# Attention and quantised linear layer on one core: another order of loads and projections ahead of the loop, and of output products behind it

## The chip, the cores and the metric

One Trainium2 chip, one of its cores. The metric is the device time of one execution in microseconds (us). Five engines run their own instruction queues and meet only through semaphores: TensorE (PE; its weight loads are shown apart as PEld), VectorE (DVE), ScalarE (ACT), GpSimd (POOL) and SyncE (SP, which here only starts transfers). Matrix products land in PSUM, eight banks of 128 partitions by 512 fp32 each.

## The reference

Eight batches of 512 tokens with 128 features. Cut to what matters:

```python
# 16 heads of 64, two null keys per head, causal, alibi bias
x  = x + layernorm(attn(layernorm(x)))
x  = x + layernorm(ffn(layernorm(x)))

# attn
xn = layernorm(x) * norm_g + norm_b
q  = l2norm(heads(xn @ Wq)) * q_scale
k, v = split(x @ Wkv)                  # of the input itself, not of xn
k  = l2norm(concat(null_k, heads(k))) * k_scale
v  = concat(null_v, heads(v))
out = softmax(mask(8 * q @ k.T - slope * distance)) @ v
return merge(out) @ Wout

# ffn: 6-bit blocks of 32 (a scale each) for input and weight
return quantise(x) @ quantise(weight).T + bias
```

## The kernel before

**Split numbers.** Products of q, k and v are made in three passes, high times high, high times low, low times high. So weights and features are split: ACT copies the high part, DVE subtracts to get the low one (`split_weights` and `low_weights`, `high_x` and `evacuate_x`, `high_q` and `split_q`, `high_k` and `split_k`).

**Loop.** Heads are taken in eight pairs, so a batch (`body`) has eight steps u. A step computes the scores of pair u in three pieces (`scores(c, u, 0..2)`, exponentials on ACT, causal masks and sums over key tiles on POOL), and, one step behind, the weighted values (`weigh`) and the row sums (`sums`) of pair u-1. It also projects q or k of two later pairs into token form (`project`, called `tok`), squares and reduces them (`squares`, `reduce_squares`, `roots`, `normalise`), and turns them back (`turn`, called `qT` and `kT`). Between these, tables fill in other work: `MIDDLE`, `LATE` and `END` give each step its value tiles (`v0` and `v1`, five key tiles each of 512 columns), the output product of the batch before (`y`), its quantised linear layer (`xd`, `f`) and the turned features of the next batch (`xT`). The first body (`first`) leaves out what has no batch before it, the last (`last`) what has none behind it.

**Banks.** Four banks (`ps_scores`) hold scores, one (`ps_heads`) weighted values, three (`ps_work`) everything else. Bank 0 (together with bank 1 for `tok`), 1 and 2 of `ps_work` are each used in a fixed order, written out in `bank_uses`, `USES_PRO` and `USES_TAIL`; `use_work` waits on TensorE until the use before has been read out (`work_evacuated`), `fetch` waits for the fill (`work_filled`).

**Prologue.** Before the first body, TensorE does in this order: wait for all eight constants (`consts_in`), sum the squares of the null keys, turn the first features twice, then project, normalise and turn the first three groups (`tok` 5, 6 and 7), each one through the same two banks, then two value tiles, then wait for the remaining loads. ACT and DVE follow with an order of their own. SP issues its loads in the order input, weight of k, weight of q, identity, ones, the six small vectors, weight of v, the late constants, output weight, input again; POOL issues the null keys and then `q_rows` and `k_rows`, the rows of the bias product.

**Tail.** After the last body, TensorE waits for the last exponentials (`exped`), because it then adds the output products of pairs 0 to 5 into the four banks of `ps_scores`; then come `weigh` and `sums` of pair 7, the products of pairs 6 and 7, and the linear layer. DVE reads y from `ps_scores`.

Lines to know: `project` L738, `scores` L758, `weigh` L780, `sums` L794, `value_tile` L806, PE's `prologue` L852, `body` L895, `tail` L914; DVE's `prologue` L1228; ACT's `prologue` L629; POOL's row loads L452 to L455; SP's loads L365 to L385.

Of the kernel before, what the change touches and what calls it, by code (L numbers as in the profile page):

```python
# [26 lines left out]
ALU = mybir.AluOpType  # L27
# [63 lines left out]
def bank_uses(first, last):  # L91
# [4 lines left out]
    for u in STEPS:  # L96
# [8 lines left out]
        if u > 0 or not first:  # L105
# [104 lines left out]
def layer(nc, ins, out):  # L210
# [4 lines left out]
    with ExitStack() as ctx:  # L215
# [73 lines left out]
        consts_in, late_in = sem("consts_in"), sem("late_in")  # L289
        weights_in = [sem(f"weights_in{i}") for i in range(3)]  # L290
        rows_in, wout_in = sem("rows_in"), sem("wout_in")
# [8 lines left out]
        root_ready = sem("root_ready")  # L300
        q_high, k_high = sem("q_high"), sem("k_high")
# [50 lines left out]
        N_CONST, N_LATE, N_ROWS = 8, 4, 6  # L352
# [5 lines left out]
        def _(sp):  # L358
# [79 lines left out]
        def _(pool):  # L438
# [57 lines left out]
            def search():  # L496
                pool.wait_ge(s_stored, S_ROUNDS * 32)
                pool.wait_ge(rows_in, 16 * N_ROWS)

# [34 lines left out]
        def _(act):  # L534
# [33 lines left out]
            def squares(c, u):  # L568
                act.wait_ge(work_filled[0], c.tok(u) + 1)
                act.activation(sq[:], ps_work[:, 0:2, :], ACT.Square).then_inc(squared, 1)  # L570
# [14 lines left out]
            def high_q(c, v):  # L585

                act.wait_ge(work_filled[TURN], c.n("qT", v) + 1)
                if not isinstance(c, Prologue):
                    act.wait_ge(scored, (c.pair(v) - 1) * 2 * NC)
                act.activation(q_hi[v % 2][:], ps_work[:, TURN, :], ACT.Copy, scale=qk_scale[:, 0:1]).then_inc(q_high, 1)  # L590

            def high_k(c, v):
                act.wait_ge(work_filled[TURN], c.n("kT", v) + 1)
                act.activation(k_hi[:, v % PAIRS, NNULL:NNULL + N], ps_work[:, TURN, :], ACT.Copy).then_inc(k_high, 1)
# [34 lines left out]
            def prologue(c):  # L629
                rstd_of(var_ready, 0, var, lnv, var_ln, rstd, rstd_ready)  # L630
                rstd_of(var_ready, 1, var, lnv, var_ln, rstd, rstd_ready)
                split_weights(0, w_k)
                split_weights(1, w_q)
                act.wait_ge(work_evacuated[1], c.w("null", 0)[0] + 1)
# [3 lines left out]
                act.wait_ge(cleared, 2)  # L638
                act.wait_ge(consts_in, 16 * N_CONST)
                high_x(c, 0)  # L640
                high_x(c, 1)
                squares(c, 5)
                roots(c, 5)
                high_k(c, PAIRS)
                squares(c, 6)
# [773 lines left out]
```

## Time and profile before

| | us |
|---|---|
| runs shown, median of 3 | 874.77 |
| lowest and highest of them | 872.39 and 878.3 |
| the profiled execution, its own time | 872.83 |
| span of that execution, first to last instruction | 871.2 |
| busy PE, PEld, DVE, ACT, POOL | 748.3, 547.0, 571.8, 489.3, 459.0 |

The busy times are sums over the span. The start and the end of the span look different from its middle, so they have to be read from their own stretches. A wait in brackets names what ended the idle time ahead of an instruction, which is not always all that the instruction was waiting for.

### The profile page before, as it was taken

Reading aid. Unit: us, or ns where it says so; the run is one execution under the profiler, and the core shown is the slowest. Engines: PE = TensorE matmul, PEld = TensorE weight load, DVE = VectorE, ACT = ScalarE, POOL = GpSimd, SP = SyncE. Lnnn points to the kernel's source line nnn. Section 1 sums busy time; section 2 is a strip of 40 time slices with the busy share of each in tenths; the row PEclk is TensorE's granted clock in tenths of the full one; section 3 lists DMA queues with packets and bytes.
Section 4 is the critical chain, followed back from the end, with each engine's and each line's share of the span. In section 5 each row is a group of like instructions: output and inputs, shape, how many; then the busy total and the mean of one; then the engine's idle time right before and its main releaser. Section 6 shows DMA issues by size and latency. Waiting matters only on the chain. (4 is left out here: it accounts for less than half of the span.)

```text
span 871.2 us, 20191 instructions
## 1 busy us (share of the span) xinstructions
PE 748.3 (86%) x6547; PEld 547.0 (63%) x6547; DVE 571.8 (66%) x1106; ACT 489.3 (56%) x967; POOL 459.0 (53%) x1172
## 2 busy tenths in 40 slices
PE   0469999998999989998899989998899989998851
PEld 0447666865668657766667667766667666675541
DVE  3446674588666886488756886488755896458436
ACT  1336776566564766466664766466565665556410
POOL 3016666456663576356654665465655565556820
PEclk9869999999999999999999999999999999999975
DMA  9100000000010001000010000000010000000000
GB/s 169 51 0 2 13 2 2 2 2 2 2 38 0 0 0 37 0 0 0 0 37 0 0 0 28 9 0 0 0 37 0 0 0 1 25 2 1 2 24 12
DMA packets 16086, 10.96 MB, mean 13 GB/s; under 512 B 1581, under 2 KB 15405, under 8 KB 15945
## 3 DMA queue, kind: packets, MB, share of 16 engines
q1 hardware_dynamic: 15510, 8.67, 4.3%
q0 software_dynamic: 512, 1.61, 1.2%
q8 instruction: 20, 0.33, 0.1%
q14 instruction: 44, 0.35, 0.1%
HBM read 8.18 MB, written 2.10 MB: 12 GB/s over the span
## 5 line engine op out<-in xcount | busy, mean ns | idle before, releaser
L469 POOL TENSOR_SCALAR_AFFINE_SELECT probs<-probs 128x128 f32<-128x128 f32 (+1 forms) x512 | 145.0, 315 | 300.5 <-ACT probs L565 299.7
L565 ACT ACTIVATE probs<-ps_scores,key_bias 128x512 f32<-128x512 f32 (+2 forms) x384 | 215.7, 615 | 107.4 <-PE ps_scores L776 101.9
L493 POOL TENSOR_TENSOR added<-added,probs 128x258 f32<-128x258 f32 (+2 forms) x384 | 166.4, 440 | 20.1
L791 PE MATMUL ps_heads<-probs,v_sb 128*64 128x512 f32 (+4 forms) x1280 | 156.9, 389 | 1.4 <-POOL probs L469 1.4
L791 PEld LDWEIGHTS ps_heads<-probs,v_sb 128*64 128x64 f32 x1280 | 82.1, 136 | 81.6 <-issue 69.8
L483 POOL TENSOR_TENSOR added<-probs 128x386 f32<-128x386 f32 x128 | 112.3, 899 | 0.0
L581 ACT ACTIVATE r_s<-ps_work 128x512 f32<-128x512 f32 x64 | 38.3, 598 | 121.3 <-PE ps_work L803 121.3
L776 PE MATMUL ps_scores<-q_hi,k_hi 64*128 64x512 f32 (+4 forms) x640 | 104.2, 322 | 0.1
L1073 DVE TENSOR_REDUCE ss<-sq 128x16 f32<-128x1024 f32 x64 | 77.9, 1218 | 32.0 <-ACT sq L570 32.0
L776 PE MATMUL ps_scores<-q_lo,k_hi 64*128 64x512 f32 (+4 forms) x640 | 93.4, 288 | 0.0
L776 PE MATMUL ps_scores<-q_hi,k_lo 64*128 64x512 f32 (+4 forms) x640 | 93.3, 288 | 0.0
L570 ACT ACTIVATE sq<-ps_work 128x1024 f32<-128x1024 f32 x64 | 65.8, 1027 | 47.4 <-PE ps_work L735 47.4
L776 PE MATMUL ps_scores<-q_rows,k_rows 39*128 39x512 f32 (+4 forms) x640 | 88.4, 288 | 0.0
L776 PEld LDWEIGHTS ps_scores<-q_hi,k_hi 64*128 64x128 f32 (+1 forms) x640 | 53.9, 165 | 29.6 <-issue 16.4
L1101 DVE SCALAR_TENSOR_TENSOR q_lo<-ps_work,qk_scale,q_hi 128x512 fp32r<-128x512 f32 x64 | 47.6, 744 | 32.2 <-ACT q_hi L590 31.8
L463 POOL TENSOR_SCALAR_AFFINE_SELECT probs<-probs 128x126 f32<-128x126 f32 x128 | 34.4, 293 | 52.5 <-ACT probs L565 52.5
L776 PEld LDWEIGHTS ps_scores<-q_hi,k_lo 64*128 64x128 f32 (+1 forms) x640 | 54.5, 166 | 2.7
L776 PEld LDWEIGHTS ps_scores<-q_rows,k_rows 39*128 39x128 f32 (+1 forms) x640 | 53.9, 164 | 2.9
L776 PEld LDWEIGHTS ps_scores<-q_lo,k_hi 64*128 64x128 f32 (+1 forms) x640 | 53.9, 164 | 2.8
L828 PEld LDWEIGHTS ps_work<-wout_sb,heads 128*128 128x128 f32 x448 | 50.5, 192 | 4.2 <-issue 4.2
L813 PE MATMUL ps_work<-ident,kn 128*128 128x128 f32 x256 | 42.4, 289 | 12.5 <-DVE q_lo L1101 8.3
L1083 DVE SCALAR_TENSOR_TENSOR kn<-r_tok,ps_work 128x1024 f32<-128x1024 f32 x32 | 39.1, 1222 | 21.2 <-ACT r_tok L576 21.2
(129 smaller groups left out, 1492.7 us busy)
## 6 DMA issues: line engine op xcount, KB each, us to landing
x_in<-in_L_attn_x_dram SPq DMA_DIRECT2D x8, 256.0 KB, 3.0
x<-in_L_attn_x_dram SPq DMA_DIRECT2D x8, 256.0 KB, 3.0
out_dram<-g_s SPq DMA_DIRECT2D x8, 256.0 KB, 2.4
k_rows<-in_krows_dram POOLq DMA_DIRECT2D x2, 626.4 KB, 11.4
heads<-in_L_attn_Wkv_dram SPq DMA_DIRECT2D x2, 512.0 KB, 11.2
heads<-in_L_attn_Wq_dram SPq DMA_DIRECT2D x1, 512.0 KB, 9.5
wout_sb<-in_L_attn_Wout_dram SPq DMA_DIRECT2D x1, 512.0 KB, 15.3
q_rows<-in_qrows_dram POOLq DMA_DIRECT2D x4, 78.0 KB, 7.4
```

Source lines behind the costliest of these rows:

```text
L469: last = pool.affine_select(out=tk, in_=tk, compare_op=ALU.is_ge, fill=0.0, base=0, pattern=[[1, width]], channel_multiplier=-1)
L483: pool.tensor_tensor(a[:], p[:, Q0[1]:N], p[:, PCOL[1]:PCOL[1] + QN[1]], ALU.add).then_inc(adding, 1)
L493: pool.tensor_tensor(a[:, at:], a[:, at:], p[:, PCOL[kt]:PCOL[kt] + QN[kt]], ALU.add) \
L565: act.activation(probs[v % 2][half][:, p0:p0 + CW[j]], ps_scores[:, k % 4, 0:CW[j]], ACT.Exp, bias=key_bias[:, 2 * v + half:2 * v + half + ...
L570: act.activation(sq[:], ps_work[:, 0:2, :], ACT.Square).then_inc(squared, 1)
L776: mm = pe.matmul(o, kk[rows[half], :], qq[u % 2][rows[half], Q0[kt]:], start=(n == 0), stop=(n == len(parts) - 1))
L791: mm = pe.matmul(ps_heads[HALF[half], Q0[kt]:], v_sb[:, kt, h0:h0 + DH], probs[u % 2][half][:, PCOL[kt]:PCOL[kt] + QN[kt]], start=(kt == 0 ...
L813: mm = pe.transpose(o[:, 128 * t:128 * t + 128], src(t), ident[:])
L828: mm = pe.matmul(o, heads[:, v, 128 * t:128 * t + 128], wout_sb[:, v, :], start=(v == 0), stop=(v == PAIRS - 1))
L1073: dve.tensor_reduce(ss[:], sq[:].rearrange("p w (g d) -> p (w g) d", d=DH), AX.X, ALU.add).then_inc(reduced, 1)
L1083: dve.scalar_tensor_tensor(dst[:].rearrange("p t (g d) -> p (t g) d", d=DH), r_tok[:].rearrange("p (g d) -> p g d", d=1).to_broadcast([128 ...
L1101: dve.scalar_tensor_tensor(q_lo[s][:], src, qk_scale[:, 0:1], q_hi[s][:], ALU.mult, ALU.subtract).then_inc(work_evacuated[TURN], 1)
```

## The change

**Loads.** SP issues the identity ahead of the weight of q and gives it a semaphore of its own (`ident_in`); the ones matrix goes behind the six small vectors. POOL issues the bias rows only when the weight of q has landed, first one of the two `q_rows` buffers with the `k_rows` of pairs 0 and 1, then the rest under a second semaphore (`rows_late`), for which TensorE waits ahead of the scores of pair 1. The waits for `w_low`, `late_in` and `wout_in` move from the prologue into the first body.

**Prologue.** Projections 6 and 7 go to the four banks of `ps_scores` (semaphores `early_filled` and `early_scaled`), so all three have banks of their own; the null keys' sum goes to `ps_heads` and behind the projections; `kT` of pair 9 goes to bank 0. ACT and DVE are put in a matching order. The value tiles `v0` 0 and 1 leave the prologue and become `u0` 0 and 1 in `END` of step 0 of the first body, both read out by DVE (before: one by DVE, one by ACT).

**Tail.** The third piece of the last pair's scores goes ahead of `sums` of pair 6, its exponentials ahead of that sum's reciprocal. The products of pairs 0 to 5 go into the last step (`yl` in `MIDDLE` of step 7), and all of y into one bank, `ps_work` 0, where only the first product in the bank has `start` and only the last has `stop`. The tail's `xd` moves to bank 1.

```diff
@@ slot
+    if first and u == 0 and table is END:
+        uses = uses + [("u0", 0), ("u0", 1)]
@@ slot, last
+        if u == 7 and table is MIDDLE:
+            uses = uses + [("yl", 0)]
-USES_PRO = [[("xT", 1), ("tok", 5), ("tok", 6), ("tok", 7)],
-            [("null", 0), ("xT", 0)],
-            [("kT", PAIRS), ("kT", PAIRS + 1), ("qT", PAIRS), ("v0", 0), ("v0", 1)]]
-USES_TAIL = [[("xd", 0)], [("f", 0)], [("sum", PAIRS - 1)]]
+USES_PRO = [[("xT", 1), ("tok", 5), ("kT", PAIRS + 1)],
+            [("xT", 0)],
+            [("kT", PAIRS), ("qT", PAIRS)]]
+USES_TAIL = [[], [("xd", 0), ("f", 0)], [("sum", PAIRS - 1)]]
-        N_CONST, N_LATE, N_ROWS = 8, 4, 6
+        N_CONST, N_LATE, N_ROWS = 7, 4, 4
@@ SP
+            sp.dma_start(ident[:], c_ident).then_inc(ident_in, 16)
             sp.dma_start(w_in[:, 1, :], wq).then_inc(weights_in[1], 16)
-            sp.dma_start(ident[:], c_ident).then_inc(consts_in, 16)
-            sp.dma_start(ones2[:], c_ones2).then_inc(consts_in, 16)
...
+            sp.dma_start(ones2[:], c_ones2).then_inc(consts_in, 16)
             sp.dma_start(w_in[:, 2, :], wkv[:, 1024:2048]).then_inc(weights_in[2], 16)
@@ POOL
-            for half in range(2):
-                for s in range(2):
-                    pool.dma_start(q_rows[s][BIAS[half], :], c_qrows).then_inc(rows_in, 16)
-                pool.dma_start(k_rows[BIAS[half], :], c_krows[half].rearrange("r u n -> r (u n)")).then_inc(rows_in, 16)
+            pool.wait_ge(weights_in[1], 16)
+            for s, loaded in enumerate((rows_in, rows_late)):
+                pairs = slice(0, 2) if s == 0 else slice(2, PAIRS)
+                for half in range(2):
+                    pool.dma_start(q_rows[s][BIAS[half], :], c_qrows).then_inc(loaded, 16)
+                    pool.dma_start(k_rows[BIAS[half], pairs.start * KEYS:pairs.stop * KEYS],
+                                   c_krows[half, :, pairs].rearrange("r u n -> r (u n)")).then_inc(loaded, 16)
@@ ACT prologue
                 split_weights(0, w_k)
+                act.wait_ge(cleared, 2)
+                high_x(c, 0)
+                act.wait_ge(consts_in, 16 * N_CONST)
+                high_x(c, 1)
                 split_weights(1, w_q)
-                act.wait_ge(work_evacuated[1], c.w("null", 0)[0] + 1)
+                squares(c, 5)
+                roots(c, 5)
+                squares(c, 6)
+                high_k(c, PAIRS)
+                act.wait_ge(null_ready, 2)
                 act.activation(null_r[:], null_sq[:], ACT.Ln).then_inc(null_ln, 1)
                 act.wait_ge(null_ln, 1)
                 act.activation(null_r[:], null_r[:], ACT.Exp, scale=-0.5).then_inc(null_r_ready, 1)
...
                 roots(c, 6)
                 high_k(c, PAIRS + 1)
-                split_weights(2, w_v)
                 squares(c, 7)
-                roots(c, 7)
                 act.wait_ge(qk_scaled, 1)
                 high_q(c, PAIRS)
+                roots(c, 7)
+                split_weights(2, w_v)
                 act.wait_ge(late_in, 16 * N_LATE)
-                evacuate_work(c, [("v0", 1)])
@@ ACT body
                     exps(c, u, 1)
+                    if c.last and u == PAIRS - 1:
+                        exps(c, u, 2)
@@ PE scores
+                    if c.first and u == 1:
+                        pe.wait_ge(rows_late, 16 * N_ROWS)
...
+                if c.first and k < 4:
+                    pe.wait_ge(early_scaled, j + 1)
@@ PE prologue
-                pe.wait_ge(consts_in, 16 * N_CONST)
...
+                pe.wait_ge(ident_in, 16)
                 turn_x(c, 0, 0)
                 turn_x(c, 0, 1)
                 project(c, 5)
-                turn(c, "kT", PAIRS)
                 x_turned(c)
                 project(c, 6)
+                project(c, 7)
+                pe.wait_ge(consts_in, 16 * N_CONST)
+                pe.wait_ge(null_ready, 1)
+                pe.matmul(ps_heads[:, 0:PAIRS * NNULL], ones2[:], null_sq[:].rearrange("p u n -> p (u n)"),
+                          start=True, stop=True).then_inc(null_summed, 1)
+                turn(c, "kT", PAIRS)
                 turn(c, "kT", PAIRS + 1)
-                project(c, 7)
                 turn(c, "qT", PAIRS)
-                pe.wait_ge(w_low, 3)
-                value_tile(c, 0, 0)
-                value_tile(c, 0, 1)
                 pe.wait_ge(rows_in, 16 * N_ROWS)
-                pe.wait_ge(wout_in, 16)
-                pe.wait_ge(late_in, 16 * N_LATE)
@@ PE body
                         weigh(c, u - 1)
+                    if c.last and u == PAIRS - 1:
+                        scores(c, u, 2)
+                    if c.behind(u - 1):
                         sums(c, u - 1)
+                    if c.first and u == 0:
+                        pe.wait_ge(w_low, 3)
+                        pe.wait_ge(late_in, 16 * N_LATE)
...
+                if c.first:
+                    pe.wait_ge(wout_in, 16)
@@ PE tail
-                pe.wait_ge(exped, B * PAIRS * 2 * NC)
-                pe.wait_ge(headed, c.pair(PAIRS - 2))
-                for t in range(TT):
-                    add_out(ps_scores[:, t, 0:DIM], t, range(PAIRS - 2))
+                o = ps_work[:, 0, :]
                 weigh(c, PAIRS - 1)
                 sums(c, PAIRS - 1)
...
+                for v in (PAIRS - 2, PAIRS - 1):
+                    pe.wait_ge(headed, c.pair(v) + 1)
+                    for t in range(TT):
+                        mm = add_out(o[:, 128 * t:128 * t + 128], t, [v], True)
                 mm.then_inc(y_summed, 1)
@@ DVE prologue
-                dve.wait_ge(null_in, 64)
-                dve.tensor_tensor(null_sq[:], null_k[:], null_k[:], ALU.mult).then_inc(null_ready, 1)
+                dve.wait_ge(cleared, 2)
                 low_weights(0, w_k)
...
                 evacuate_x(c, 0)
                 evacuate_x(c, 1)
                 low_weights(1, w_q)
...
+                reduce_squares(c, 5)
+                normalise(c, 5)
+                reduce_squares(c, 6)
+                dve.wait_ge(null_summed, 1)
+                dve.tensor_copy(null_sq[:].rearrange("p u n -> p (u n)"), ps_heads[:, 0:PAIRS * NNULL]).then_inc(null_ready, 1)
+                split_k(c, PAIRS)
+                normalise(c, 6)
+                split_k(c, PAIRS + 1)
...
+                dve.wait_ge(qk_scaled, 1)
+                split_q(c, PAIRS)
                 reduce_squares(c, 7)
                 normalise(c, 7)
-                dve.wait_ge(qk_scaled, 1)
-                split_q(c, PAIRS)
+                low_weights(2, w_v)
                 dve.wait_ge(late_in, 16 * N_LATE)
-                evacuate_v(c, 0, 0)
```

## Rows read from the trace of the kernel before

**Rows 1.** The page's 40 equal slices: busy tenths of TensorE, clock granted in tenths.

```profile
PE   0469999998999989998899989998899989998851
...
PEclk9869999999999999999999999999999999999975
```

**Rows 2.** Windows, second step of the first batch: start:end, length, busy us by engine, PEclk.

```profile
67.90:80.00 12.10, 12.10 (x118) 9.29 (x114) 6.73 (x15) 9.70 (x19) 8.49 (x25) 1.00 0.01 2
```

**Rows 3.** Timeline to the first weights: start, us, engine, line, operation, [idle before <-releaser].

```profile
3.10 0.43 SPq L370 DMA_DIRECT2D ident<-in_ident_dram  x1
5.77 1.11 POOL L454 DMA_DIRECT2D q_rows<-in_qrows_dram  x2
5.90 0.48 SPq L373 DMA_DIRECT2D b_sb<-in_L_attn_norm_b_dram  x1
...
9.56 1.11 DVE L1031 TENSOR_SCALAR xn<-xln,mv,rstd 128x128 f32<-128x128 f32 x4 [0.51 <-ACT rstd L600]
...
12.16 1.06 ACT L627 ACTIVATE w_q_hi<-heads 128x1024 fp32r<-128x1024 f32 x1 [1.69 <-DMA heads<-in_L_attn_Wq_dram]
...
13.34 1.22 DVE L1225 TENSOR_TENSOR w_k_lo<-heads,w_k_hi 128x1024 fp32r<-128x1024 f32 x1
```

**Rows 4.** DMA issues: out<-in, queue, count, KB each, median us from issue to landing.

```profile
ident<-in_ident_dram SPq DMA_DIRECT2D x1, 64.0 KB, 7.4
b_sb<-in_L_attn_norm_b_dram SPq DMA_DIRECT2D x1, 0.5 KB, 6.5
k_rows<-in_krows_dram POOLq DMA_DIRECT2D x2, 626.4 KB, 11.4
```

**Rows 5.** Timeline, first features and first projected group (k of pair 8).

```profile
24.25 0.61 PE L856 MATMUL ps_work<-null_sq,ones 128*128 128x16 f32 x2 [24.25 <-DMA ks_sb<-in_L_attn_k_scale_dram]
...
27.16 0.69 DVE L1055 TENSOR_TENSOR xlnT_lo<-ps_work,xlnT_hi 128x512 fp32r<-128x512 f32 x1 [2.09 <-ACT xlnT_hi L607]
27.20 0.78 ACT L609 ACTIVATE tmp<-ps_work,b_sb,g_sb 128x512 f32<-128x512 f32 x1 [0.17 <-PE ps_work L813]
...
28.08 0.55 PE L733 MATMUL ps_work<-w_k_hi,xlnT_hi 128*128 128x256 f32 x1 [0.92 <-ACT tmp L609]
...
30.56 0.41 PE L735 MATMUL ps_work<-w_k_hi,xlnT_lo 128*128 128x256 f32 x1
...
33.89 1.22 DVE L1083 SCALAR_TENSOR_TENSOR kn<-r_tok,ps_work 128x1024 f32<-128x1024 f32 x1 [0.60 <-ACT r_tok L576]
35.17 1.12 PE L813 MATMUL ps_work<-ident,kn 128*128 128x128 f32 x4 [4.19 <-DVE kn L1083]
...
36.32 0.60 ACT L594 ACTIVATE k_hi<-ps_work 128x512 fp32r<-128x512 f32 x1 [2.53 <-PE ps_work L813]
```

**Rows 6.** Timeline, third projected group and the first step of the loop.

```profile
46.92 1.22 DVE L1073 TENSOR_REDUCE ss<-sq 128x16 f32<-128x1024 f32 x1 [2.35 <-ACT sq L570]
...
48.54 0.67 ACT L590 ACTIVATE q_hi<-ps_work,qk_scale 128x512 fp32r<-128x512 f32 x1
...
49.86 0.75 DVE L1101 SCALAR_TENSOR_TENSOR q_lo<-ps_work,qk_scale,q_hi 128x512 fp32r<-128x512 f32 x1
...
55.71 1.09 PE L813 MATMUL ps_work<-ident,qn 128*128 128x128 f32 x4 [0.84 <-ACT v_sb L623]
...
62.12 1.22 DVE L1083 SCALAR_TENSOR_TENSOR qn<-r_tok,ps_work 128x1024 f32<-128x1024 f32 x1 [0.59 <-ACT r_tok L576]
...
63.39 0.50 PE L733 MATMUL ps_work<-w_v_hi,xlnT_hi 128*128 128x512 f32 x1 [1.76 <-DVE qn L1083]
...
65.84 0.50 PE L733 MATMUL ps_work<-w_v_hi,xlnT_hi 128*128 128x512 f32 x1 [0.78 <-DVE v_sb L1067]
...
66.74 0.39 PE L776 MATMUL ps_scores<-q_hi,k_hi 64*128 64x258 f32 x2
```

**Rows 7.** Timeline, last step and tail.

```profile
825.61 0.44 PE L801 MATMUL ps_work<-probs,ones 128*64 128x126 f32 x4 [0.47 <-POOL added L493]
...
829.33 7.25 PE L828 MATMUL ps_scores<-wout_sb,heads 128*128 128x128 f32 x48 [1.48 <-ACT probs L565]
```

More of the change, by code:

```diff
@@ L568, in squares @@
             def squares(c, u):
-                act.wait_ge(work_filled[0], c.tok(u) + 1)
-                act.activation(sq[:], ps_work[:, 0:2, :], ACT.Square).then_inc(squared, 1)
+                if isinstance(c, Prologue) and u > 5:
+                    act.wait_ge(early_filled, u - 5)
+                    act.wait_ge(reduced, u - 5)
+                    src = ps_scores[:, 2 * (u - 6):2 * (u - 6) + 2, :]
+                else:
+                    act.wait_ge(work_filled[0], c.tok(u) + 1)
+                    src = ps_work[:, 0:2, :]
+                act.activation(sq[:], src, ACT.Square).then_inc(squared, 1)
             def roots(c, u):
@@ L741, in project @@
                 cols = slice(128 * (v % PAIRS), 128 * (v % PAIRS) + 256)
+                early = isinstance(c, Prologue) and u > 5
                 if isinstance(c, Prologue) and u < 7:
                     pe.wait_ge(w_low, 1 if what == "k" else 2)
-                use_work(c, "tok", u)
-                pe.wait_ge(work_evacuated[1], c.late(u))
+                if not early:
+                    use_work(c, "tok", u)
+                    pe.wait_ge(work_evacuated[1], c.late(u))
+                dst = ps_scores[:, 2 * (u - 6):2 * (u - 6) + 2, :] if early else ps_work[:, 0:2, :]
                 for t in range(TT):
                     at = lead + 128 * t
-                    o = ps_work[:, t // 2, 256 * (t % 2):256 * (t % 2) + 256]
+                    o = dst[:, t // 2, 256 * (t % 2):256 * (t % 2) + 256]
                     mm = product(o, [x_[:, at:at + 128] for x_ in src], [w[:, cols] for w in weights])
-                mm.then_inc(work_filled[0], 1)
+                mm.then_inc(early_filled if early else work_filled[0], 1)
             def turn(c, what, v):
                 src, col = (qn if what == "qT" else kn), 128 * (v % 2)
-                pe.wait_ge(work_evacuated[0], c.tok(step_of(what[0], v)) + 1)
-                transposes(use_work(c, what, v), lambda t: src[:, t, col:col + 128], work_filled[TURN])
+                scaled = step_of(what[0], v)
+                if c.first and scaled < 0 or isinstance(c, Prologue) and scaled > 5:
+                    pe.wait_ge(early_scaled, scaled % PAIRS - 5)
+                else:
+                    pe.wait_ge(work_evacuated[0], c.tok(scaled) + 1)
+                transposes(use_work(c, what, v), lambda t: src[:, t, col:col + 128], filled(c, what, v))
             def scores(c, u, j):
@@ L804, in sums, with value_tile @@
                 mm.then_inc(work_filled[TURN], 1)
[L806 to L807 removed]
+            def value_tile(c, what, t):
+                half = int(what[1])
+                o = use_work(c, what, t)
                 product(o, [p[:, 128 * t:128 * t + 128] for p in xlnT],
[L809 removed]
+                        [w[:, 512 * half:512 * half + 512] for w in w_v]).then_inc(filled(c, what, t), 1)
             def transposes(o, src, done):
@@ L823, in x_turned, with add_out @@
                 pe.wait_ge(xn_split, c.b + 2)
-            def add_out(o, t, pairs):
+            def add_out(o, t, pairs, shared=False):
                 for v in pairs:
                     mm = pe.matmul(o, heads[:, v, 128 * t:128 * t + 128], wout_sb[:, v, :],
-                                   start=(v == 0), stop=(v == PAIRS - 1))
+                                   start=(v == 0 and not (shared and t > 0)),
+                                   stop=(v == PAIRS - 1 and not (shared and t < TT - 1)))
                 return mm
@@ L1067, in evacuate_v @@
                     ins_ = dve.tensor_copy(v_sb[:, t, cols], src)
-                ins_.then_inc(evacuated(c, f"v{half}", t), 1)
+                ins_.then_inc(evacuated(c, what, t), 1)
             def reduce_squares(c, u):
@@ L1077, in normalise @@
                 what, v = group_of(u)
-                fetch(c, "tok", u)
+                early = isinstance(c, Prologue) and u > 5
                 dve.wait_ge(rooted, c.pair(u) + 4)
+                if early:
+                    dve.wait_ge(early_filled, u - 5)
+                    src = ps_scores[:, 2 * (u - 6):2 * (u - 6) + 2, :]
+                else:
+                    fetch(c, "tok", u)
+                    src = ps_work[:, 0:2, :]
                 if u == 7 or not isinstance(c, Prologue):
-                    dve.wait_ge(work_filled[TURN], c.n(what + "T", v - 1) + 1)
+                    n, bank = c.w(what + "T", PAIRS + 1 if early else v - 1)
+                    dve.wait_ge(work_filled[bank], n + 1)
                 dst = qn if what == "q" else kn
@@ L1209, in evacuate @@
                 for what, t in uses:
-                    if what in ("v0", "v1") and (t == 0 or not shared):
-                        evacuate_v(c, int(what[1]), t)
+                    if what in ("u0", "v0", "v1") and (t == 0 or not shared):
+                        evacuate_v(c, what, t)
                     if what == "y":
```

85 lines of the change are left out of this document (33 added, 52 removed).

## The prediction

> **What bounds the kernel now.** I read the slices of the page first. TensorE is at 9 tenths in nearly all of them, but not in the first three nor in the last two, and the granted clock is below full in slices 1 to 3 and the last two [rows 1]. The window of one step inside the first batch shows why the middle cannot be moved by this change: TensorE is busy 12.10 of 12.10 us at a clock of 1.00 [rows 2]. So what counts is how early TensorE enters the loop and how soon the last step comes to its end, and I read the timeline of both ends next. The reader is to see there that TensorE's first instruction comes at 24.25 us and waits for a transfer of a few hundred bytes, the last of the small vectors; that k of the first group takes from 28.08 to 35.11 through projection, squares, reduction, roots and scaling; and that its turn comes only then, at 35.17 [rows 5]. The third group runs the same chain around 47 to 50 us; the first body starts at 55.71, and its first value tile at 63.39 [rows 6]. At the other end, TensorE stands still 0.47 us for POOL's sums and 1.48 us for the last exponentials before the output products begin at 829.33 [rows 7]. The profiled execution took 872.83 us, 1.6 more than its span of 871.2; the median of the runs shown is 874.77, 1.9 above it. The sum goes against 872.83.
>
> **The loads.** The weight of q landed at 12.16, b_sb (issued behind it, at 5.90) 6.5 us later at 12.4; POOL's rows went out from 5.77 on, and the two large ones took 11.4 us in the median [rows 3, 4]. The small vectors that b_sb leads arrive one by one until 24.25 [rows 5], that is, while the large rows move. After the change POOL issues nothing big before the weight of q has landed. Then the small vectors should land close behind the weight, as b_sb did 0.3 us behind it. For the seven constants I take 13.0 us. The bounds are 11.9, before which an earlier arrival helps nothing (below), and 24.25, if the rows had no part in it. I choose near the lower one because b_sb is the nearest row: of the same kind, in the same queue, and ahead of the large rows.
>
> Of small elements the Trainium skill has a rule that speaks against this ("DMA: Bandwidth & Descriptors", Specifications): transfers under 512 B run as read-modify-write and miss the line rate. By it the vectors are slow whoever shares the engines, the constants come at 24.25 again, and the time would be 858 (first rival). b_sb's 0.3 us behind the weight does not agree with it; the late ones do.
>
> The moved transfers and waits I cost at nothing. The identity landed at 10.5 (3.10 and 7.4) in the old place [rows 3, 4] and goes one large load earlier; even at 10.5, turning (1.12), copying (0.60) and subtracting (0.69) would end at 13.0 [rows 5]. The weight of q waits for one more 64 KB load, but ACT takes it up only after the features, about 14.5. TensorE waits for the first bias rows at about 28; issued at 12.2 and with the old rows' 11.4 us [rows 4] they are there at about 24 to 26. The later rows are needed in step 1, some 10 us after the loop's first value tile, so near 46, and have 30 us. On POOL only masks are queued behind its new wait, and the first of them belongs to step 0. The weight of v lies right behind the constants in SP's queue and is taken up by ACT about 17 us after them, the late constants by TensorE some 6 us after that; that is more than the 11.4 us of a larger load among the others [rows 4].
>
> **From the constants to the loop.** ACT's copy with scale and shift (0.78, then a hop of 0.06) lets project(5) start at 13.84 if the constants come at 13.0. VectorE sets a floor: xn ends at 10.67, the low weight of k takes 1.22, the low features 0.69, so 12.75 with hops [rows 3, 5]. That is why constants before 11.9 gain nothing. From project(5) to scaled k it is 7.03 us as before (28.08 to 35.11), since nobody else is busy by then: the low weight of q is made meanwhile. Scaled k: 20.87.
>
> Projections 6 and 7 are made beside that chain, in their own banks. A projection took 2.9 us at the slow start (28.08 to 30.97) [rows 5]. In a row they would run to 22.4 if all three were as slow, which would hold the turn of k back by 1.5 us; with the clock back at full after the first it is nothing. I take nothing, as TensorE now works without a break there.
>
> What is left is one chain through ACT and VectorE, with hops of 0.06: turn k (1.12), high part (0.60), two small functions for the null keys (0.5, from the gap of 0.60 that two of the same kind make before kn), roots (0.60 with hops) and scaling of q (1.22), turn q (1.12), high and low part (0.67, 0.75), then on VectorE reduction (1.22), roots (0.60), scaling of the third group (1.22), the low weight of v (1.22), low q of pair 1 (0.75), and the first body's own group: reduction, roots, scaling (1.22, 0.60, 1.22) [rows 3, 5, 6]. With hops that is 14.98, so step 0 comes to its first value tile at 35.85 instead of 63.39 [rows 6]: 27.5 us earlier. Turns at the upper clock level instead of 1.2 GHz would take about half of 1.12; two lie on the path, so up to 1.1 more gain.
>
> **The moved value tiles.** Two tiles join step 0. A tile costs TensorE its passes (65.84 to 66.74, 0.90) and the wait for the readout of the one before (0.78), as all four of that run share bank 1 [rows 6]. Two are 3.4 us, and as step 1 is full [rows 2], I count all of it. Bounds: 0, if the loop found slack for it, and 5.2, if the passes ran at half the clock. Net gain at the start: 24.2.
>
> **The tail.** The third score piece of the last pair now stands where TensorE waited 0.47 for POOL, and its exponentials are done while TensorE adds the products of pairs 0 to 5 into a free bank, so the wait of 1.48 [rows 7] goes too. The 48 passes themselves (7.25 us) stay, in one bank instead of four; masks and sums of pair 7 are hidden under them. Gain 1.95; bounds 0 (something else holds pair 7) and 1.95. What follows, up to the end, stays: it is VectorE's chain.
>
> **Sum.** 27.5 less 3.4 plus 1.95 is 26.1; 872.83 less 26.1 is 846.7. I say 847.
>
> **Rivals.**
> 1. *The small vectors stay slow.* Place: the wait of ACT's second feature copy and all behind it. For it: they land further and further apart up to 24.25 [rows 5]. Against it: b_sb, and that the lateness falls together with the large rows [rows 4]. Every us after 13.0 costs one; at 24.25 it is 11.25 more, so 858. Halfway, 852.
> 2. *More gain than I count.* The loop swallows the two tiles (3.4) and the clock is up early (1.1), constants at 11.9 (1.1): 841. Against it is the full step [rows 2].
> 3. *The change does little.* The order in front gives nothing, because the same two engines make every group, and only the loads count: project(5) 14.2 us earlier, less 3.4 for the tiles, 861 without the tail. To come within 1% the constants would also have to stay late, beyond 20 us. Against it: the order takes two waits for a bank out of TensorE's path.
> 4. *Slower, by the clock.* The granted clock comes back to full in the first batch, around slice 3 [rows 1]. If the gaps of the new order kept it at 1.2 GHz in the loop, a step that is full at 12.1 us [rows 2] would take up to twice that. Each such step costs 12; after 2.2 steps the 26 us are gone, after 3 it is over 1% slower, about 883 with three. Against it: the first body keeps the same dense order of projection and scores.
>
> **How the numbers follow.** The forecast (843 to 851, all of it with constants at 11.9 to 17) 0.67; rival 1 0.17, half of it beyond 855; rival 2 0.07; rival 3 0.06, of which 0.05 within 1%; rival 4 0.03. About 1% is what a measurement of this kernel can tell from no change, 8.7 us here: so faster 0.92, same 0.05, slower 0.03. The range 842 to 855 leaves out the late half of rival 1 (0.085), most of rival 2's end (0.03), and rivals 3 and 4: 2 in 10. The unknown costs fit into it: half a clock in the moved tiles (1.8), slow projections (1.5) and no gain in the tail (1.95) together give 852.
>
> **What would show each step.** Right: TensorE's first transposes near 9 to 11 us instead of 25.2, project(5) at 13 to 14.5, no gap between projections 6 and 7, the first value tile of step 0 near 36, four tiles in a row in bank 1 behind it (two of them u0) with waits of 0.8, then the same step length as before; at the end, no idle time between the last sums of pair 6 and the 48 passes. Wrong: ACT's copy with shift later than 17 (rival 1), a wait for the bias rows before the first body, value tiles with TensorE still at 1.2 GHz, a step of the loop longer than 12.1, or the 48 passes taking more than 7.3 us in one bank.

## The result and the profile after

| | before | after |
|---|---|---|
| median, us | 873.58 (872.3 to 878.3) | 851.64 (847.14 to 852.25) |
| the profiled execution | 872.83 | 852.11 |
| its span | 871.2 | 850.5 |

The ratio is 0.9723 with a 95% interval of 0.969 to 0.9756. The rest of this section takes the 20.7 us between the two spans apart.

TensorE now works from slice 0 on, but at the start its clock is still below full, as in [rows 1]. The page's slices of after:

```profile
PE   4699999988999899998999889998899989998961
...
PEclk9689999999999999999999999999999999999985
```

**Start.** The timeline of after answers [rows 5, 6] (start, us, engine, line, operation, idle time before and what ended it):

```profile
9.33 1.11 PE L844 MATMUL ps_work<-ident,xln 128*128 128x128 f32 x4 [9.33 <-DMA ident<-in_ident_dram]
...
11.51 0.56 POOL L461 DMA_DIRECT2D q_rows<-in_qrows_dram  x1 [5.63 <-DMA heads<-in_L_attn_Wq_dram]
...
12.53 0.78 ACT L627 ACTIVATE tmp<-ps_work,b_sb,g_sb 128x512 f32<-128x512 f32 x1 [1.38 <-DMA ones<-in_ones_dram]
...
13.41 0.55 PE L752 MATMUL ps_work<-w_k_hi,xlnT_hi 128*128 128x256 f32 x1 [1.40 <-ACT tmp L627]
...
18.38 0.31 PE L752 MATMUL ps_scores<-w_q_hi,xnT_hi 128*128 128x256 f32 x1
...
34.93 0.47 PE L752 MATMUL ps_work<-w_v_hi,xlnT_hi 128*128 128x512 f32 x1 [1.61 <-DVE qn L1126]
...
38.12 0.79 PE L752 MATMUL ps_work<-w_v_hi,xlnT_hi 128*128 128x512 f32 x1 [0.78 <-DVE v_sb L1103]
...
40.55 0.80 PE L752 MATMUL ps_work<-w_v_hi,xlnT_hi 128*128 128x512 f32 x1 [0.78 <-DVE v_sb L1103]
...
44.56 0.58 PE L806 MATMUL ps_scores<-q_hi,k_hi 64*128 64x258 f32 x2
```

The constants are there at 12.5, TensorE projects from 13.41 to 20.2 with no wait, and the first value tile of step 0 starts at 34.93, 28.46 us before the 63.39 of [rows 6]. But then a tile takes 2.43 us (38.12 to 40.55) where passes and wait of [rows 6] make 1.68 (0.90 and 0.78): the wait for the readout is the same 0.78, but the passes take 1.65 instead of 0.90. The windows show at which clock. First before, then after (start:end, length, then busy us and, in brackets, number of instructions of PE, PEld, DVE, ACT and POOL, then granted clock, DMA share, GB/s):

```profile
63.40:66.00 2.60, 1.82 (x7) 1.20 (x8) 1.23 (x2) 0.65 (x2) 1.99 (x3) 1.00 0.00 0
66.00:70.00 4.00, 4.00 (x45) 3.41 (x45) 0.95 (x2) 1.64 (x3) 1.34 (x7) 1.00 0.02 4
```

```profile
26.00:30.00 4.00, 3.78 (x18) 3.58 (x20) 3.47 (x4) 2.05 (x5) 0.00 (x0) 0.50 0.09 16
...
33.00:35.00 2.00, 0.39 (x4) 0.18 (x2) 1.44 (x2) 1.93 (x6) 0.59 (x2) 1.00 0.00 0
35.00:40.00 5.00, 3.98 (x9) 2.17 (x9) 1.27 (x3) 0.60 (x1) 2.00 (x3) 0.55 0.00 0
40.00:45.00 5.00, 3.66 (x10) 2.10 (x12) 1.52 (x3) 0.00 (x0) 0.00 (x0) 0.50 0.00 0
45.00:49.00 4.00, 4.00 (x36) 3.96 (x35) 0.86 (x2) 1.73 (x3) 1.68 (x7) 0.50 0.02 4
49.00:52.00 3.00, 3.00 (x26) 2.42 (x25) 1.35 (x2) 2.06 (x3) 2.43 (x7) 0.98 0.01 3
```

In after the clock is at 0.50 from 26 to 30 and at 1.00 from 33 to 35. Behind that almost idle stretch (TensorE busy 0.39 of 2.00 us) it drops to 1.2 GHz (0.50 to 0.55) and stays there for the tiles and for the scores and the projection behind them, up to 49. In before the tiles, scores and projection ran at 1.00.

**Loop and tail.** VectorE scales the heads of each pair once, 64 times in all; the first, the 62nd and the last of these mark the stretches. Before, then after (timeline of VectorE):

```profile
77.20 0.69 DVE L1108 TENSOR_TENSOR heads<-ps_heads,r_s 128x512 f32<-128x512 f32 x1 [0.92 <-ACT r_s L583]
...
821.62 0.69 DVE L1108 TENSOR_TENSOR heads<-ps_heads,r_s 128x512 f32<-128x512 f32 x1
...
841.22 0.69 DVE L1108 TENSOR_TENSOR heads<-ps_heads,r_s 128x512 f32<-128x512 f32 x1 [10.29 <-ACT r_s L583]
```

```profile
56.96 0.69 DVE L1151 TENSOR_TENSOR heads<-ps_heads,r_s 128x512 f32<-128x512 f32 x1 [0.85 <-ACT r_s L599]
...
804.63 0.69 DVE L1151 TENSOR_TENSOR heads<-ps_heads,r_s 128x512 f32<-128x512 f32 x1
...
820.52 0.69 DVE L1151 TENSOR_TENSOR heads<-ps_heads,r_s 128x512 f32<-128x512 f32 x1 [5.46 <-ACT r_s L599]
```

At the first row after leads by 20.24 us, at the second by 16.99, at the third by 20.70; behind the last both need 29.98 to the end of the span. So the loop, which was to stay as it was, loses 3.25, and the tail gains 3.71. A batch of eight steps, read between every eighth of these rows, takes 99.56 us before and 100.04 after (medians of the six intervals behind the first).

In the tail the waits of 0.47 and 1.48 [rows 7] are gone, and the 48 passes are shorter too. After, timeline of TensorE:

```profile
809.51 0.82 PE L833 MATMUL ps_work<-added,ones 128*64 128x386 f32 x4
810.25 5.62 PE L859 MATMUL ps_work<-wout_sb,heads 128*128 128x128 f32 x48
```

They took 7.25 in [rows 7], where the clock fell under them. Windows of before:

```profile
829.30:832.00 2.70, 2.67 (x16) 2.68 (x17) 1.59 (x3) 0.00 (x0) 2.54 (x8) 0.69 0.26 74
832.00:834.00 2.00, 2.00 (x13) 2.00 (x12) 0.00 (x0) 0.00 (x0) 1.30 (x4) 0.57 0.59 163
```

In after the clock is 1.00 in the whole of this stretch.

### The profile page after: what moved, and what is told of

Its sections match the earlier page's. It is cut to its first block, busy times and chain, and to the rows that moved or that the text cites. A ratio compares the mean times of both kernels' runs of the same rounds, so it can differ in the third digit from the quotient of the medians.

```text
span 850.5 us, 20168 instructions
## 1 busy us (share of the span) xinstructions
PE 750.3 (88%) x6547; PEld 547.1 (64%) x6547; DVE 572.3 (67%) x1107; ACT 488.1 (57%) x966; POOL 459.5 (54%) x1174
## 4 chain that ended last, share of the span: by engine, by line
PE 49%; DVE 27%; issue 11%; ACT 10%; DVEq 1%; SPq 1%; POOL 1%; DMA 1%; ACTq 0%; POOLq 0%
PE ps_scores L806 13%; PE ps_work L859 7%; PE ps_work L752 6%; PE ps_work L754 4%; PE ps_work L753 4%; DVE k_lo L1137 4%; PE ps_work L844 4%; PE ps_heads L821 4%; ACT probs L574 4%; PE ps_work L833 3%; PE ps_work L831 2%; DVE tmp L1066 2%; DVE u_sb L1066 2%; DVE v_sb L1103 2%; DVE xln L1066 2%
## 5 line engine op out<-in xcount | busy, mean ns | idle before, releaser
L586 ACT ACTIVATE sq<-ps_work 128x1024 f32<-128x1024 f32 x62 | 63.7, 1027 | 41.2 <-PE ps_work L754 41.2
L859 PEld LDWEIGHTS ps_work<-wout_sb,heads 128*128 128x128 f32 x512 | 57.9, 192 | 6.6 <-issue 5.4
L859 PE MATMUL ps_work<-wout_sb,heads 128*128 128x128 f32 x512 | 59.8, 277 | 1.0 <-DVE heads L1151 1.0
L1126 DVE SCALAR_TENSOR_TENSOR qn<-r_tok,ps_work 128x1024 f32<-128x1024 f32 x31 | 37.9, 1222 | 22.4 <-ACT r_tok L592 22.4
L833 PE MATMUL ps_work<-added,ones 128*64 128x386 f32 x256 | 52.4, 487 | 0.0
```

What stands on the lines that cost most here:

```text
L586: act.activation(sq[:], src, ACT.Square).then_inc(squared, 1)
L833: mm = pe.matmul(o[HALF[half], Q0[1]:], ones[:], added[u % 2][half][:], start=True, stop=True)
L859: mm = pe.matmul(o, heads[:, v, 128 * t:128 * t + 128], wout_sb[:, v, :], start=(v == 0 and not (shared and t > 0)), stop=(v == PAIRS - 1 ...
```

## The experiments

Each is the kernel after with one edit, but for the first, which is the kernel before. The medians of before beside them are 873.21 (wait order, roots last, no idle, rows early), 873.34 (other banks, both, old tail, rows early and whole) and 873.56 (loads alone).

### The loads

**Loads alone.** Before, with SP's new order and POOL's wait; rows whole, projections, tiles and tail as before.

```diff
@@ SP
+            sp.dma_start(ident[:], c_ident).then_inc(consts_in, 16)
             sp.dma_start(w_in[:, 1, :], wq).then_inc(weights_in[1], 16)
-            sp.dma_start(ident[:], c_ident).then_inc(consts_in, 16)
-            sp.dma_start(ones2[:], c_ones2).then_inc(consts_in, 16)
...
+            sp.dma_start(ones2[:], c_ones2).then_inc(consts_in, 16)
@@ POOL
+            pool.wait_ge(weights_in[1], 16)
```

> The kernel before, with the loads alone changed: SP issues the identity ahead of the weight of q and the ones behind the six small vectors, POOL issues its rows (whole, unsplit, all six waited for where the loop starts) when the weight of q has landed. Order of projections, banks, value tiles and tail as before. Theory L (the small vectors are late because of the large rows): all constants by 12.5 to 13, TensorE's null product at 13 instead of 24.25, project(5) at about 16.6 instead of 28.08, so the first body and everything behind it 11.3 us earlier: 862 (859 to 864), ratio 0.987. With the 21.9 us of the whole change that leaves about 10.5 for the order of projections, the banks and the tail. Rival (the loads only help together with the order, since the old order waits for something else next): project(5) later than 20, 868 or more. Second rival (TensorE, started earlier, sits at 1.2 GHz for longer): project(5) at 16.6, but first value tile of step 0 less than 9 us earlier than 63.39.

Measured 862.76 (861.6 to 866.17), ratio 0.9868 (0.9827 to 0.9909), so 10.8 of the 21.9 us. From the timeline of TensorE, and VectorE's first heads:

```profile
12.21 0.61 PE L857 MATMUL ps_work<-null_sq,ones 128*128 128x16 f32 x2 [12.21 <-DMA ones<-in_ones_dram]
...
16.03 0.55 PE L734 MATMUL ps_work<-w_k_hi,xlnT_hi 128*128 128x256 f32 x1 [0.91 <-ACT tmp L610]
...
51.86 0.51 PE L734 MATMUL ps_work<-w_v_hi,xlnT_hi 128*128 128x512 f32 x1 [1.67 <-DVE qn L1084]
...
69.74 0.69 DVE L1109 TENSOR_TENSOR heads<-ps_heads,r_s 128x512 f32<-128x512 f32 x1 [0.92 <-ACT r_s L584]
```

Project(5) comes 12.05 us earlier and the first value tile (51.86) 11.53, as theory L has it. In its profiled execution (span 864.5, only 6.7 under before) 4.1 of that is gone by the first heads (69.74, 7.46 earlier), and the window of the tiles says where:

```profile
51.80:57.00 5.20, 4.35 (x11) 2.56 (x11) 1.32 (x4) 0.72 (x2) 2.00 (x4) 0.54 0.00 0
```

This kernel has the old place and number of the tiles, so the fall of the clock is not a matter of the two that were moved.

**Rows early.** POOL's wait alone removed.

```diff
-            pool.wait_ge(weights_in[1], 16)
```

> The changed kernel with POOL's bias rows issued at once, without waiting for the weight of q. Theory L (the rows share the transfer engines with the small vectors and delay them): the constants come at 20 us or later instead of 12.4, the copy with shift and the first projection with them, and the time rises by as much, to 859 or more. Rival (issue order on SP alone did it): constants at 12 to 14, 852.

**Rows early and whole.** The rows without POOL's wait, in the order and the pieces of before.

```diff
-            pool.wait_ge(weights_in[1], 16)
-            for s, loaded in enumerate((rows_in, rows_late)):
...
+            for half in range(2):
+                for s in range(2):
+                    pool.dma_start(q_rows[s][BIAS[half], :], c_qrows).then_inc(rows_in, 16)
+                pool.dma_start(k_rows[BIAS[half], :], c_krows[half].rearrange("r u n -> r (u n)")).then_inc(rows_in, 16)
```

> The changed kernel with POOL's bias rows issued at once and whole, in the order of the kernel before (two transfers of 626 KB of k_rows instead of 157 and 470). Theory L (large row transfers issued among the small vectors are what delays them): the constants come at 18 to 24 us instead of 12.4 or 15.3, time 858 to 865. Rival (most of it was the order of the transfers on SP): constants at 15 to 16, 855 to 856.

The first gave 855.07 (854.82 to 856.35), ratio 0.9795 (0.9778 to 0.9813), the second 858.9 (857.26 to 862.8), ratio 0.9849 (0.9823 to 0.9874). ACT's copy with shift, first and then second:

```profile
15.34 0.78 ACT L626 ACTIVATE tmp<-ps_work,b_sb,g_sb 128x512 f32<-128x512 f32 x1 [4.28 <-DMA ones<-in_ones_dram]
```

```profile
23.23 0.78 ACT L623 ACTIVATE tmp<-ps_work,b_sb,g_sb 128x512 f32<-128x512 f32 x1 [12.13 <-DMA ones<-in_ones_dram]
```

So the large rows do hold the constants back: with both parts undone they come 10.7 us later than in after. But my theory that POOL's wait does it was a miss: without it the constants come 2.8 us later, not at 20 or later. The other 7.9 come from the pieces and their order: with the split, 157 KB of `k_rows` go first where it was 626 KB, and the first large piece goes out at 8.30 instead of 6.83, when SP has issued the last constant (7.84). In the two kernels with early whole rows the constant that lands last is the one issued near 8 us, whichever it is: here the ones matrix (64 KB, issued at 8.03, landed 15.2 us later), in before the last `ks_sb` (0.2 KB, issued at 8.29, 15.9 us later).

The second kernel also measures the moved tiles by themselves, since its clock is 1.00 from 41 to 54. One of its windows, in the middle of the tiles:

```profile
46.00:50.00 4.00, 2.43 (x9) 1.16 (x7) 1.38 (x2) 0.60 (x1) 1.17 (x2) 1.00 0.00 0
```

The first value tile and the first heads:

```profile
45.03 0.47 PE L748 MATMUL ps_work<-w_v_hi,xlnT_hi 128*128 128x512 f32 x1 [1.80 <-DVE qn L1120]
...
62.24 0.69 DVE L1145 TENSOR_TENSOR heads<-ps_heads,r_s 128x512 f32<-128x512 f32 x1 [0.85 <-ACT r_s L595]
```

From the one to the other it is 17.21 us, against 13.81 in before (63.39 to 77.20): 3.40 for two tiles more.

### The clock in step 0

**No idle time ahead of the tiles.** Six more products into `ps_heads`, read by nobody.

```diff
@@ body, ahead of step 0's tiles
+                        for i in range(6):
+                            pe.matmul(ps_heads[:], xlnT[0][:, 0:128], w_v[0][:, 0:512], start=True, stop=True)
```

> The changed kernel with six products of 512 columns added, whose result nobody reads, ahead of the first value tile of step 0, where TensorE stands still for 1.6 us. Theory C (this standstill lets the granted clock fall, and the four tiles and the start of step 1 then run at 1.2 GHz): the clock stays up from about 32 us on, a tile comes every 1.7 us instead of 2.43, the first weighted heads come 4 to 5 us earlier, and the time is 847 to 848. Rival (four tiles through one bank are what is slow): tiles stay at 2.4 us, and the time is 852 to 853.

Measured 848.03 (846.12 to 851.26), ratio 0.971 (0.9675 to 0.9745). The tiles ran at full clock, 1.76 us each, yet the clock fell behind them:

```profile
33.00:35.00 2.00, 1.75 (x8) 1.14 (x7) 1.82 (x2) 1.45 (x4) 0.76 (x4) 1.00 0.00 0
35.00:40.00 5.00, 2.95 (x11) 1.44 (x9) 1.83 (x3) 0.60 (x1) 1.56 (x2) 1.00 0.00 0
40.00:46.00 6.00, 5.70 (x40) 5.21 (x41) 1.69 (x3) 1.73 (x3) 1.93 (x8) 0.59 0.01 3
```

First heads 54.50, 2.5 earlier than in after, where 4 to 5 was expected. The time came out as theory C had it, its mechanism did not: the clock did not stay up. And tiles at full clock need no filling ahead of them. Wait order (below) has the idle time ahead of the tiles, and its windows are

```profile
33.00:35.00 2.00, 0.41 (x2) 0.39 (x3) 1.77 (x2) 1.57 (x4) 0.76 (x4) 1.00 0.00 0
35.00:40.00 5.00, 3.16 (x12) 1.63 (x10) 1.67 (x4) 0.60 (x1) 1.68 (x2) 1.00 0.00 0
```

Its clock fell behind the tiles, too (0.60 from 40 to 45). So the idle time ahead of the tiles does not by itself decide when the clock falls; TensorE waits among them as well (busy 2.95 of 5.00 us).

**Other banks.** The first moved tile goes into `ps_heads`, ahead of the wait for `qn`, the second into bank 2, ahead of the tiles of bank 1; VectorE reads both out.

```diff
@@ uses of step 0, first body
-    if first and u == 0 and table is END:
-        uses = uses + [("u0", 0), ("u0", 1)]
...
+        if first and u == 0:
+            c += [("u0", 1)]
@@ body
+                        product(ps_heads[:], [p[:, 0:128] for p in xlnT],
+                                [w[:, 0:512] for w in w_v]).then_inc(tile_filled, 1)
...
+                    if c.first and u == 0:
+                        value_tile(c, "u0", 1)
```

> The changed kernel with the two moved value tiles in banks that are free in step 0: the first in the bank of the weighted values, ahead of the scaling that the other tiles wait for, the second in bank 2. So TensorE has work in the standstill and no wait for a readout between tiles. Theory C (the standstill and the waits between tiles in one bank cost time and let the granted clock fall): the third score piece of step 0 comes at about 38.5 us instead of 44.6, the first weighted heads at 49 to 51 instead of 57, the time is 844 to 846. Rival (the clock falls there whatever TensorE has to do): only the waits go, 848 to 850.

Measured 843.52 (842.38 to 843.91), ratio 0.9659 (0.9643 to 0.9675). Timeline of TensorE, the first heads, and windows:

```profile
31.67 0.48 PE L753 MATMUL ps_heads<-w_v_hi,xlnT_hi 128*128 128x512 f32 x1
...
33.62 0.50 PE L753 MATMUL ps_work<-w_v_hi,xlnT_hi 128*128 128x512 f32 x1 [1.01 <-DVE qn L1133]
...
36.96 0.39 PE L807 MATMUL ps_scores<-q_hi,k_hi 64*128 64x258 f32 x2
...
47.35 0.69 DVE L1158 TENSOR_TENSOR heads<-ps_heads,r_s 128x512 f32<-128x512 f32 x1 [0.86 <-ACT r_s L600]
```

```profile
33.00:35.00 2.00, 1.38 (x6) 1.16 (x7) 1.17 (x2) 1.12 (x3) 1.43 (x4) 1.00 0.00 0
35.00:40.00 5.00, 4.92 (x48) 3.95 (x46) 2.50 (x5) 1.86 (x4) 1.97 (x8) 1.00 0.01 3
```

The scores behind the tiles start at 36.96 instead of 44.56, TensorE is busy 4.92 of 5.00 us, the clock stays at 1.00 and the first heads come at 47.35, 9.6 earlier than in after and more than I expected. The four runs lie within 1.5 us; those of after spread over 5.1, and the fastest of them (847.14) has the highest mean granted clock, 0.976, where the other three have 0.966 to 0.970. Of the seven kernels that have the moved tiles in bank 1, six show a fall of the clock between the first value tile and the first heads (all but rows early and whole); of the two with other banks, this one and both, none does. The edit takes out the waits and fills the idle time at once, so what each of the two does for the clock is not shown apart.

### The waits of `normalise`

In before, `normalise` waits for the bank, then for the roots (`rooted`), then for the turn. The change put `rooted` first. **Wait order** puts it back between, **roots last** behind both.

```diff
@@ normalise, wait order
-                dve.wait_ge(rooted, c.pair(u) + 4)
                 if early:
...
                     src = ps_work[:, 0:2, :]
+                dve.wait_ge(rooted, c.pair(u) + 4)
                 if u == 7 or not isinstance(c, Prologue):
                     n, bank = c.w(what + "T", PAIRS + 1 if early else v - 1)
                     dve.wait_ge(work_filled[bank], n + 1)
@@ normalise, roots last
+                dve.wait_ge(rooted, c.pair(u) + 4)
```

> The changed kernel with one edit: in the scaling step of VectorE the wait for the roots stands between the other two waits again, as in the kernel before, and not ahead of both. Theory W (two waits that are still to be gone through once the roots are there cost the chain about 0.1 us a time): the gap from roots to scaling in the loop falls from 0.69 to 0.58, step 3 of a batch from 14.45 to 14.35, and the whole by about 2.7 us, to about 849. Rival (the loop is longer because of where the first steps start, or by the bank order): gap and steps stay, 852.

> The changed kernel with the wait for the roots put behind both other waits. Theory W: another 0.1 us less for each scaling on the chain, gap about 0.47, step 3 at about 14.25, so 846 to 847. If only the order of before were special: as with the wait in the middle, 849. Rival (waits are free): 852.

Measured 848.03 (844.67 to 849.96), ratio 0.97 (0.9667 to 0.9732), and 844.4 (843.01 to 847.21), ratio 0.967 (0.9641 to 0.9699). The runs share the restless start of after, so the loop is read from the traces. VectorE's scaling of q and of k in the fourth batch, in before, after, wait order and roots last, with its idle time behind the roots in brackets:

```profile
396.96 1.22 DVE L1083 SCALAR_TENSOR_TENSOR qn<-r_tok,ps_work 128x1024 f32<-128x1024 f32 x1 [0.58 <-ACT r_tok L576]
...
409.75 1.22 DVE L1083 SCALAR_TENSOR_TENSOR kn<-r_tok,ps_work 128x1024 f32<-128x1024 f32 x1 [0.69 <-ACT r_tok L576]
```

```profile
377.92 1.22 DVE L1126 SCALAR_TENSOR_TENSOR qn<-r_tok,ps_work 128x1024 f32<-128x1024 f32 x1 [0.69 <-ACT r_tok L592]
...
390.73 1.22 DVE L1126 SCALAR_TENSOR_TENSOR kn<-r_tok,ps_work 128x1024 f32<-128x1024 f32 x1 [0.71 <-ACT r_tok L592]
```

```profile
376.85 1.22 DVE L1126 SCALAR_TENSOR_TENSOR qn<-r_tok,ps_work 128x1024 f32<-128x1024 f32 x1 [0.59 <-ACT r_tok L592]
...
389.63 1.22 DVE L1126 SCALAR_TENSOR_TENSOR kn<-r_tok,ps_work 128x1024 f32<-128x1024 f32 x1 [0.69 <-ACT r_tok L592]
```

```profile
374.02 1.22 DVE L1126 SCALAR_TENSOR_TENSOR qn<-r_tok,ps_work 128x1024 f32<-128x1024 f32 x1 [0.63 <-ACT r_tok L592]
...
386.67 1.22 DVE L1126 SCALAR_TENSOR_TENSOR kn<-r_tok,ps_work 128x1024 f32<-128x1024 f32 x1 [0.60 <-ACT r_tok L592]
```

The order alone moves the idle time by 0.02 to 0.11 us (after against wait order 0.10 and 0.02, against roots last 0.06 and 0.11), and what is behind it moves along: a batch takes 99.56, 100.04, 99.68 and 99.50 us in the four. From first to 62nd heads it is 744.42, 747.67, 747.27 and 744.59; in the third, the first batch is 1.65 longer than in after, and the clock fell once in it (0.58 from 99 to 103). Four scalings of q and four of k in a batch make 0.48 us for wait order and 0.68 for roots last; the batches got shorter by 0.36 and 0.54. So theory W's direction holds in both, with smaller sizes in the loop than it had forecast: 0.40 us and 3.08 from first to 62nd heads, where 2.7 and 5 to 6 were expected. That the times came about as expected all the same (849, and 846 to 847) is luck: the first value tile came at 34.60 and 34.97, as in after, but the first heads 2.19 and 3.41 earlier, as the clock was down for a shorter time in step 0. Why a batch of wait order takes 0.12 longer than one of before stays open.

**Both.** Other banks and roots last together.

> Both together: the value tiles in other banks and the wait for the roots behind the other two. If the two gains are independent (one at the start, one in each batch), 838 to 841; if the shorter loop step was only another phase of the same start, as with one of them, 844.

Measured 840.97 (840.01 to 842.5), ratio 0.9632 (0.9615 to 0.9648): better than both kernels, by 10.7 us than after. First to 62nd heads 744.80, as in roots last, where other banks alone takes 747.56. So the two gains add up, as forecast (838 to 841), and here the loop's part shows without a fall of the clock behind the first value tile in either kernel.

### The tail

**Old tail.** The last step and the tail of before, the rest of after.

```diff
@@ body, last step
-                    if c.last and u == PAIRS - 1:
-                        scores(c, u, 2)
@@ tail
-                o = ps_work[:, 0, :]
+                pe.wait_ge(exped, B * PAIRS * 2 * NC)
+                pe.wait_ge(headed, c.pair(PAIRS - 2))
+                for t in range(TT):
+                    add_out(ps_scores[:, t, 0:DIM], t, range(PAIRS - 2))
```

> The changed kernel with the tail of the kernel before (products of pairs 0 to 5 behind the last exponentials, four banks). By the prediction's sum the tail is worth 1.95 us: 853 to 854. Theory T (the standstill ahead of these products also let the clock fall, and 48 passes took 7.25 us instead of 5.62): it is worth 3.6 us, the 48 passes again take about 7 us and the time is 855 to 856.

Measured 852.24 (850.26 to 855.81), ratio 0.9769 (0.9739 to 0.98). The medians are 0.6 us apart and the ratios 4.0, so the times alone don't size it. Timeline of TensorE:

```profile
805.12 0.44 PE L828 MATMUL ps_work<-probs,ones 128*64 128x126 f32 x4 [0.47 <-POOL added L499]
...
808.84 5.62 PE L856 MATMUL ps_scores<-wout_sb,heads 128*128 128x128 f32 x48 [1.48 <-ACT probs L572]
```

Both waits are back with their length, and from the 62nd to the last heads it is 17.96 us against 15.89 in after: 2.07 for the new tail. But the 48 passes took 5.62 here, as the clock stayed at 1.00, and not about 7 as theory T has it; in before and in loads alone, with the same tail, they took 7.25 and the stretch 19.60. So the other 1.64 of the 3.71 come from the clock, and the old tail does not always bring its fall. Whether it makes it more likely is open: with the old tail it fell here in two of three kernels, with the new one in none of eight (15.87 to 15.89 us from the 62nd to the last heads in all of them).

## Why the prediction was right, and where its sum was off

The forecast was a gain of 26.1 us on the profiled time, and 20.7 came (852.11 instead of 846.7). The median, 851.64, lies in the range of 842 to 855, but just above the 843 to 851 that had most of the chances. Term by term, in its order:

- **Loads: right.** Constants at 12.5 where 13.0 was taken, first transposes at 9.33, project(5) at 13.41 where 13.84 was. That the large rows hold up the vectors is shown by loads alone and by rows early and whole; which edit to credit was not, as the split does more than POOL's wait. Rival 1 fell. Its price at the start held: with constants 10.70 us later the first value tile came 10.10 later (45.03 in rows early and whole). That this kernel's time, 858.9, is close to the rival's 858 is luck: in its profiled execution the first heads came only 5.28 later than in after, as the clock did not fall behind the first value tile. The rule on transfers under 512 B (the Trainium skill, "DMA: Bandwidth & Descriptors", Specifications) does not explain the lateness here: `ks_sb`, of 0.2 KB in both, landed 9.0 to 15.9 us after issue before and 4.3 to 5.0 after.
- **Constants to the loop: right.** From project(5) to the first value tile 21.52 us, 22.01 predicted. Projections 6 and 7 followed without a gap, and the clock came up at 18.38, inside projection 6. It did not stay up: from 26 to 30 it was 0.50 again, under the first body's own projection and its first scores. With the loads, 28.46 instead of 27.54.
- **Moved tiles: mis-sized, the largest error.** 3.4 is what they cost at full clock (3.40 in rows early and whole). In the profiled execution first tile to first heads took 22.03 instead of 13.81, so 8.22, beyond the bound of 5.2. That bound let the clock fall in the two moved tiles alone; what it did was to fall for the whole rest of the step, other tiles, scores and projection too. It is one of the signs of being wrong that the prediction lists, value tiles at 1.2 GHz. Among the kernels with this order of tiles the same stretch took 17.2 to 22.0 us (20.18 in wait order, 18.58 in roots last, 18.36 in old tail). 4.8 us lost.
- **Loop: a term that was missing.** "The same step length as before" was not so: 0.48 us a batch, 3.25 in all. The cause is the wait for `rooted`, which the change moved ahead of the wait for the bank; the cut diff ahead of the prediction does not show it, and the sum has no term for it. The step that failed is the reading of [rows 2]: one full step in the first batch was taken for the whole loop. From 377.50 to 477.00 of before, a whole batch, TensorE is busy 91.87 of 99.50 us, so a later scaling can lengthen the step.
- **Tail: mechanism right.** 1.95 predicted, 2.07 by the old tail. The profiled pair showed 3.71, since the clock fell in before's execution and not in after's. This hid part of the two losses, by luck.
- **Rival 4** was there in a small form: the clock, not in the loop but in one step of it. **Rival 3**'s price has a slip: 872.83 less 14.2 plus 3.4 is 862, not 861; nothing hangs on it.

The terms close: 26.1 and 0.92 more at the start, less 4.82 and 3.25, and 1.76 more in the tail, is 20.7. The range held because the unknown costs that it was built from (5.25 us together) were of the size of those that came, though not the same; that is luck in part, as two losses that the sum did not have (4.82 and 3.25) were offset by gains that it did not have either (0.92 and 1.76).

## What to carry to other kernels

A transfer that nobody needs yet can hold up the start (12.05 us of project(5) in loads alone): look up what lands last ahead of the first matmul, and what large transfer is under way then. When work is moved into a step, count the clock with the work: tiles that wait for each other's readout in one bank leave TensorE idle for much of the time (busy 2.43 of 4.00 us in rows early and whole), while the same tiles in other banks cost nothing that shows: from the start of the scaling of q that the other tiles wait for to the first heads it is 15.00 us with five tiles in other banks (32.35 to 47.35) and 15.08 with three in before (62.12 to 77.20). And where an engine waits for several things, try the one that comes last as the last in the code (roots last had the shortest batch, 99.50); a diff that only swaps waits can have a price per use.

## What the runs showed that was not expected

- Two more waits behind the one that the profile puts last cost VectorE 0.06 and 0.11 us (the scalings of q and of k shown, after against roots last), and a batch 0.5 us (100.04 against 99.50).
- The granted clock differs between executions of the same stretch. With five tiles in step 0 it was 1.00 behind the first of them in one kernel (rows early and whole) and 0.50 to 0.55 in another (after), with TensorE busy 2.43 of 4.00 us (46 to 50) and 3.98 of 5.00. The Trainium skill ("TensorE: Matmul & The Clock Gate", Part 1: The HAM clock gate) says of a kernel's start that the number of slow matmuls differs from run to run of one kernel. Here the mean granted clock of the four runs of after differs, 0.966 to 0.976, and the traces show such falls in the middle and in the tail as well. What decides it in one execution stays open.
